# Window attention: bias added into SBUF, one subtraction of four on GpSimd, value products as 64-row tiles in the first quarter

## The diff under test

The bias addition writes its sum to the SBUF tile `e` instead of back to PSUM; the maximum and the subtraction then work on `e`. The subtraction of quarter 1 is done by GpSimd. The scores of quarter `q` now wait for the bias addition of `q - 2`. The value products of a row are made in quarter 0, as 16 products over 64 rows each, into the score banks of buffer 0; ACT copies one half out in quarter 0, DVE the other in quarter 1, and the scores of quarter 2 wait for both. GpSimd gathers the windows one quarter later.

```diff
 # GpSimd
-                    pool.wait_ge(vt_mm, CREDIT + 2 * (BC + c + 1 - 2))
+                    pool.wait_ge(vt_mm, CREDIT + BC + c + 1 - 2)
...
+                def centre(c, q):
+                    by_head = e[:, q].rearrange("p w (h m) -> p w h m", m=WN)
+                    pool.wait_ge(maxed, CREDIT + BQ + 4 * c + q + 1)
+                    pool.tensor_tensor(by_head, by_head, mx[:, q % 2, :].rearrange("p (w h) -> p w h", w=2).unsqueeze(3)
+                                       .to_broadcast([P, 2, NH, WN]), ALU.subtract).then_inc(pool_centred, 1)
...
+                    if q == 1:
+                        centre(c, q)
                     if q == 3 and not is_first(c):
                         residual(k - (1 - j), (j + 1) % 2, c - 1)
-                    if q == 1 and not (isinstance(k, int) and k == NW - 1):
-                        stage(k + 1, j, c + 2)
                     if q == 2:
                         text_steps(k, 4 * j + 2)
+                    if q == 2 and not (isinstance(k, int) and k == NW - 1):
+                        stage(k + 1, j, c + 2)
 # TensorE
                 def k_product(j, c):
                     pe.wait_ge(staged, CREDIT + BC + c + 1)
-                    pe.wait_ge(vt_out, CREDIT + 2 * (BC + c))
+                    if c in (1, 2):
+                        pe.wait_ge(q_out, CREDIT + BC + c)
+                    elif c > 2:
+                        pe.wait_ge(proj_out, CREDIT + BC + c - 2)
...
-                def v_products(j, c, half_row, before):
-                    if half_row:
-                        pe.wait_ge(vt_out, CREDIT + 2 * (BC + c) + 1)
-                    elif before is not None:
-                        pe.wait_ge(proj_out, CREDIT + BC + before + 1)
-                    else:
-                        pe.wait_ge(q_out, CREDIT + BC + c + 1)
-                    for w in range(4):
-                        win = 4 * half_row + w
-                        m = pe.matmul(gp[0:2 * WN, w * P:(w + 1) * P],
-                                      xw[:, j, win * 2 * WN:(win + 1) * 2 * WN], p["wv"],
-                                      start=True, stop=True)
+                def v_products(j, c):
+                    pe.wait_ge(biased, CREDIT + BQ + 4 * c + 1)
+                    for win in range(NW):
+                        for half in range(2):
+                            rows = slice(64 * half, 64 * half + 64)
+                            m = pe.matmul(scores[0:2 * WN, 0, half, win * C:win * C + C],
+                                          xw[rows, j, win * 2 * WN:(win + 1) * 2 * WN], p["wv"][rows, rows],
+                                          start=True, stop=True)
                     m.then_inc(vt_mm, 1)
 
                 def score(j, c, q):
...
-                    pe.wait_ge(centred, CREDIT + BQ + g + 1 - 2)
+                    pe.wait_ge(biased, CREDIT + BQ + g + 1 - 2)
+                    if q == 2:
+                        pe.wait_ge(vt_out, CREDIT + 2 * (BC + c + 1))
...
-                    if q == 0 and not is_first(c):
-                        v_products(j, c, 1, None)
...
                     elif ahead:
                         score(1 - j, c + 1, 0)
+                    if q == 0:
+                        v_products(j, c)
...
                     if behind:
                         values(jb, cb, qb)
-                    if q == 3 and ahead:
-                        v_products(1 - j, c + 1, 0, None if is_first(c) else c - 1)
 # ScalarE
-                def vt_copy(j, c, half_row):
-
-                    act.wait_ge(vt_mm, CREDIT + 2 * (BC + c) + half_row + 1)
+                def vt_copy(j, c):
+
+                    act.wait_ge(vt_mm, CREDIT + BC + c + 1)
                     act.wait_ge(pv_mm, CREDIT + 8 * (BC + c - 1))
                     for odd in range(2):
...
+                        m = act.activation(value_slots(j, 1, odd), value_rows(1, odd), ACT.Copy,
+                                           scale=core.paritymask[:, odd * HD:odd * HD + 1])
                     m.then_inc(vt_out, 1)
 
                 def exponential(c, q):
                     g = c * 4 + q
-                    act.wait_ge(centred, CREDIT + BQ + g + 1)
+                    if q == 1:
+                        act.wait_ge(pool_centred, CREDIT + BC + c + 1)
+                    else:
+                        act.wait_ge(centred, CREDIT + 3 * (BC + c) + (1, 1, 2, 3)[q])
...
-                    if q == 0 and not is_first(c):
-                        vt_copy(j, c, 1)
...
                         exponential(*quarter_before(c, q))
+                    if q == 0:
+                        vt_copy(j, c)
...
-                    if q == 3 and ahead:
-                        vt_copy(1 - j, c + 1, 0)
 # VectorE
                     dve.wait_ge(s_mm, CREDIT + BQ + g + 1)
-                    dve.tensor_tensor(sc, sc, p["bias"][:, kind:kind + 2, :], ALU.add).then_inc(biased, 1)
+                    dve.wait_ge(t_mm, CREDIT + BQ + g + 1 - 4)
+                    dve.tensor_tensor(e[:, q], sc, p["bias"][:, kind:kind + 2, :], ALU.add).then_inc(biased, 1)
+
+                def maximum(c, q):
+                    g = c * 4 + q
+                    dve.wait_ge(biased, CREDIT + BQ + g + 1)
+                    if q == 3:
+                        dve.wait_ge(pool_centred, CREDIT + BC + c + 1)
+                    dve.tensor_reduce(mx[:, q % 2, :].rearrange("p (w h) -> p w h", w=2),
+                                      e[:, q].rearrange("p w (h m) -> p w h m", m=WN), AX.X, ALU.max).then_inc(maxed, 1)
 
                 def centre(c, q):
...
+                    dve.tensor_tensor(by_head, by_head, mx[:, q % 2, :].rearrange("p (w h) -> p w h", w=2).unsqueeze(3)
                                       .to_broadcast([P, 2, NH, WN]), ALU.subtract).then_inc(centred, 1)
+
+                def vt_copy(j, c):
+                    dve.wait_ge(vt_mm, CREDIT + BC + c + 1)
+                    dve.wait_ge(pv_mm, CREDIT + 8 * (BC + c - 1))
+                    for odd in range(2):
+                        m = dve.tensor_scalar(value_slots(j, 0, odd), value_rows(0, odd),
+                                              core.paritymask[:, odd * HD:odd * HD + 1], None, ALU.mult)
+                    m.then_inc(vt_out, 1)
...
                     add_bias(k, c, q)
...
-                    centre(c, q)
+                    maximum(c, q)
                     if q % 2 == 0 and not is_first(c):
                         divide(c - 1, q // 2)
+                    if q == 1:
+                        vt_copy(j, c)
+                    else:
+                        centre(c, q)
```

More of the change, by code:

```diff
@@ L61 @@
     "mlp_down mlp_closed mlp_written at_staged at_k_masked at_resid at_zeroed at_q_mm at_q_out at_k_mm "
-    "at_k_out at_vt_mm at_vt_out at_scores at_biased at_maxed at_centred at_exped "
+    "at_k_out at_vt_mm at_vt_out at_scores at_biased at_maxed at_centred at_pool_centred at_exped "
     "at_summed at_inverted at_t_mm at_t_out at_pv at_o_out at_proj at_proj_out tx_step "
@@ L369, in attention @@
     s_mm, biased, maxed, centred, exped = s("at_scores"), s("at_biased"), s("at_maxed"), s("at_centred"), s("at_exped")
+    pool_centred = s("at_pool_centred")
     summed, inverted = s("at_summed"), s("at_inverted")
@@ L391, in attention, with value_slots, value_rows @@
         gp = core.ps(ctx, f"at{blk}_gp", [P, 512])
+        def value_slots(j, half, odd):
+            to = slice(16 + odd * HD, 16 + odd * HD + HD)
+            return vb[:, j, :, :].rearrange("p w (h d) -> p w h d", d=32)[:, :, 4 * half:4 * half + 4, to]
+        def value_rows(half, odd):
+            return scores[0:2 * WN, 0, half, :].rearrange("p (w h d) -> p w h d", w=NW, d=2 * HD)[:, :, :, odd * HD:odd * HD + HD]
         def schedule(emit_prep, emit_slot, finish, eng, unrolled=False):
@@ L618, in projection @@
                     else:
-                        pe.wait_ge(vt_out, CREDIT + 2 * (BC + NCH))
+                        pe.wait_ge(proj_out, CREDIT + BC + NCH - 2)
                     for half in range(2):
@@ L656, in prep @@
                     q_product(0, 0)
-                    v_products(0, 0, 0, None)
-                    v_products(0, 0, 1, None)
                     score(0, 0, 0)
@@ L813, in prep @@
                     q_copies(0, 0)
-                    vt_copy(0, 0, 0)
-                    vt_copy(0, 0, 1)
                 def quarter_before(c, q):
@@ L868, in add_bias @@
                     dve.wait_ge(s_mm, CREDIT + BQ + g + 1)
-                    dve.tensor_tensor(sc, sc, p["bias"][:, kind:kind + 2, :], ALU.add).then_inc(biased, 1)
+                    dve.wait_ge(t_mm, CREDIT + BQ + g + 1 - 4)
[7 more added lines that the diff above has]
+                                      e[:, q].rearrange("p w (h m) -> p w h m", m=WN), AX.X, ALU.max).then_inc(maxed, 1)
                 def centre(c, q):
                     g = c * 4 + q
[L874 to L878, removed]
```

(7 more changed lines are left out.)

## The computation

```python
qkv = (xw @ qkv_w.T + qkv_b).reshape(B_, 49, 3, 8, 8).transpose(2, 0, 3, 1, 4)
q, k, v = qkv[0], qkv[1], qkv[2]
attn = jnp.einsum('bhnd,bhmd->bhnm', q * 8 ** -0.5, k)
attn = attn + rpb[rpi].transpose(2, 0, 1)[None]      # + the mask of the shifted block
attn = jax.nn.softmax(attn, axis=-1)
o = jnp.einsum('bhnm,bhmd->bhnd', attn, v).transpose(0, 2, 1, 3).reshape(B_, 49, 64)
o = o @ proj_w.T + proj_b
```

## Baseline

| | |
|---|---|
| time, median of 3 runs | 1996.84 us (1996.11 to 1998.34) |
| profiled execution: own time, span | 1996.44 us, 1994.5 us |
| PE busy | 1620.8 us (81%) |
| DVE busy | 1355.7 us (68%) |
| ACT busy | 1348.5 us (68%) |
| POOL busy | 1293.0 us (65%) |
| first and last score matmul start | 86.3 and 702.9 us |

### Its profile

How to read it: one execution, slowest core, us unless ns; L and a number is a source line. 1 busy time by engine, 2 the same in 40 slices (tenths; PEclk the granted TensorE clock), 3 DMA queues, 4 the chain that set the end, 5 groups by cost and what they waited for, 6 DMA issues and landing times. The chain is left out here.

```text
span 1994.5 us, 43394 instructions
## 1 busy us (share of the span) xinstructions
PE 1620.8 (81%) x15064; PEld 646.9 (32%) x15064; DVE 1355.7 (68%) x1937; ACT 1348.5 (68%) x2690; POOL 1293.0 (65%) x1462
## 2 busy tenths in 40 slices
PE   6699997887999969867776777677776586599999
PEld 2255554224555522312221222222221122233332
DVE  4488885335888841498999999999999624422221
ACT  6588886665888866767766677677765377455555
POOL 4756662336676640389999999999999622255554
PEclk9899998998999989967677667777665699799999
DMA  2000000000000000256655566556655000255553
GB/s 77 4 6 5 8 5 3 1 1 5 8 6 8 3 2 1 53 130 134 143 120 117 134 136 133 116 124 133 137 126 115 22 0 1 48 114 124 112 117 82
DMA packets 61896, 130.36 MB, mean 65 GB/s; under 512 B 19264, under 2 KB 38528, under 8 KB 59392
## 3 DMA queue, kind: packets, MB, share of 16 engines
q1 hardware_dynamic: 61696, 127.73, 28.6%
HBM read 110.27 MB, written 17.44 MB: 64 GB/s over the span
## 5 line engine op out<-in xcount | busy, mean ns | idle before, releaser
L1449 POOL TENSOR_TENSOR mb_hc<-mb_hst,mb_crep 128x396 f32<-128x396 f32 x512 | 516.0, 1026 | 40.6 <-DVE mb_hst L1405 36.8
L1405 DVE TENSOR_TENSOR_SCAN mb_hst<-mb_da,mb_carry,mb_dr 128x396 f32<-128x396 f32 x448 | 465.3, 1039 | 0.0
L1269 ACT ACTIVATE mb_da<-mb_rep,a_t 128x396 f32<-128x396 f32 x512 | 304.6, 619 | 153.6 <-DVE mb_hst L1405 146.4
L1391 DVE TENSOR_TENSOR mb_dr<-mb_rep,mb_brep 128x396 f32<-128x396 f32 x512 | 287.6, 562 | 6.0 <-issue 5.9
L1219 PE MATMUL mb_ysum<-mb_hc,pack_mamba 128*32 128x396 f32 x1024 | 161.0, 713 | 109.8 <-POOL mb_hc L1449 109.3
L1649 ACT ACTIVATE me_hid<-me_ps,pack_moe 128x396 f32<-128x396 f32 x256 | 137.1, 587 | 124.9 <-PE me_ps L1586 124.9
L462 POOL TENSOR_TENSOR at_km<-at_kf,pack_base 128x784 f32<-128x784 f32 x128 | 192.3, 1513 | 44.1 <-ACT at_kf L707 42.8
L1637 POOL TENSOR_TENSOR me_xm<-y,me_spread 128x396 f32<-128x396 f32 x128 | 130.5, 1026 | 130.6 <-PE me_ps L1586 80.1
L1207 PE MATMUL mb_brep<-mb_bc,pack_mamba 32*128 32x396 f32 x256 | 157.2, 703 | 30.9 <-DVE mb_dr L1391 30.4
L869 DVE TENSOR_TENSOR at_scores<-at_scores,bias 128x784 f32<-128x784 f32 x128 | 125.5, 981 | 78.4 <-PE at_scores L557 75.9
L737 ACT ACTIVATE at_pt<-at_tp 98x512 f32<-98x512 f32 x256 | 137.4, 588 | 30.0 <-PE at_tp L569 29.9
(11 more groups left out here) (215 smaller groups left out, 3096.0 us busy)
## 6 DMA issues: line engine op xcount, KB each, us to landing
mb_rep<-dt_rows SPq DMA_DIRECT2D x128, 396.0 KB, 6.8
mb_crep<-c_rows SPq DMA_DIRECT2D x128, 198.0 KB, 8.4
me_spread<-c_rows SPq DMA_DIRECT2D x32, 792.0 KB, 8.1
dt_rows<-mb_dtu SPq DMA_DIRECT2D x32, 396.0 KB, 2.4
out_dram<-me_tok SPq DMA_DIRECT2D x32, 99.0 KB
tx_w<-txt_w_dram SPq DMA_DIRECT2D x12, 129.0 KB, 2.1
pack_swin<-swin_dram SPq DMA_DIRECT2D x2, 649.5 KB, 6.0
pack_mamba<-mamba_dram SPq DMA_DIRECT2D x1, 1040.5 KB, 8.6
```

The source lines that it names most:

```text
L1269: act.activation(da[:, g % DAB, :], rep[:, k % 2, w % 4, 0, :], ACT.Exp, scale=p["A"][:, w:w + 1]).then_inc(decay, 1)
L1391: dve.tensor_tensor(dr[g % DRB][:, :CH], rep[:, k % 2, w % 4, 1, :], brep[g4 % 2][:, :CH], ALU.mult).then_inc(driven, 1)
L1405: dve.tensor_tensor_scan(hst[:, g % HSB, :], da[:, g % DAB, :], dr[g % DRB][:, :CH], before, ALU.mult, ALU.add).then_inc(scanned, 1)
L1449: pool.tensor_tensor(hc[:, g % HCB, :], hst[:, g % HSB, :], crep[:, k % 2, w // 4, :], ALU.mult).then_inc(hc_done, 1)
```

## Measured

Run time went up by 0.95%.

The changed kernel takes 2016.41 us (2013.18 to 2021.85) beside 1997.59 us of the kernel before: ratio 1.0095, 95% interval 1.0066 to 1.0125. It is slower by 0.95%, where 1966 us was forecast.

What follows compares the result with a forecast made beforehand. TensorE was taken to bound the attention passes; saving 1.36 us in each of 32 rows gives 43 us, of which 70 to 75%, about 31 us, was kept: 1966 us, range 1948 to 1992.

Steps and rivals of the forecast that it cites:

- TensorE sets the pace: In both attention passes TensorE is the limit, busy 96.22 of 100 us at clock 1.00; DVE 82.49, ACT 81.99, POOL 64.51.
- the value products get cheaper by 1.36 us per row: On TensorE, 2.53 us of old value products and wait go, about 1.17 us comes; over 32 rows, 43 us.
- The 1.17 us: Forecast TensorE time per row for 32 passes of new value products, from 16 passes of same-shape transposes in about 0.58 us.
- the one gap per row: TensorE's only gap: the second half of the value products waits 0.43 us for ACT's copy out of the shared bank.
- DVE's loop with the copy in it: DVE work near 12.5 us per row plus about 1.2 us idle after the copy: 13.5 to 14, TensorE 13.9.
- The other side: Slower case (0.10): value copies between quarter 0 and 2 scores stall TensorE 1.5 us or more per row; near 2004 us.
- Operands in SBUF may save DVE a little: On DVE in the attention passes, operands in SBUF may save a little time; no size given.
- GpSimd has room: POOL, busy 64.51 of 100 us, can take one subtraction of 1.5 to 2 us per row.

## Looking back

### Why the prediction was wrong

**The main cause.** DVE's half of the value copy stands in its order behind the text scan and the maximum, and the scores of quarter 2 wait for it. In the twelve rows with a text scan TensorE stops there for 2.3 to 4.0 us (42.6 us over all rows), and behind many of these stops its granted clock falls. With the copy alone moved up, right behind the bias addition, the kernel took 1971.73 us instead of 2016.41: the 45 us are the cost of that place in the order, and without it the change would have been 1.3% faster than before instead of 0.95% slower.

**What made the stop long.** With the copy left in its place and all subtractions given back to DVE the kernel took 1979.90 us. So most of the cost of the place needs the subtraction on GpSimd. In the changed kernel GpSimd does a fourth of the subtractions (1501 ns each) ahead of its text steps, whose result the scan reads: the scan waited 11.3 us for it in 12 rows and took 1715 ns in the mean, against no such wait and 991 ns before. The scan before and in the changed kernel (both passes; busy us, mean ns, idle before, releaser):

```profile
L903 DVE TENSOR_TENSOR_SCAN tx_hs<-tx_coef,tx_xc 128x128 f32<-128x128 f32 x12 | 11.9, 991 | 0.0
```

```profile
L921 DVE TENSOR_TENSOR_SCAN tx_hs<-tx_coef,tx_xc 128x128 f32<-128x128 f32 x12 | 20.6, 1715 | 11.3 <-POOL tx_xc L491 11.3
```

The length of the scan is GpSimd's doing too. It reads two operands from SBUF, and in all six traces each scan starts during a masking on GpSimd and ends 0.28 us behind that masking's end. In the changed kernel it starts 0.08 us behind the masking's start and takes 1.72 us; with the copy moved up and all subtractions on DVE, ten of the twelve start 1.31 us behind it and take 0.48 us. The 991 ns of the kernel before, with its start 0.80 us behind, are held up as well.

The two causes work together, and what they give back must not be added: taking away either gives back 45 or 36.5 us, taking away both 45 (1971.38 us).

**The clock's share** is read from rows, as no run isolated it. Two rows with a text scan in the changed kernel, each taken from its key product to the next, with stops of 2.26 and 2.27 us, took 16.55 us at clock 1.00 and 18.07 us at a mean of 0.91. Their difference is 1.5 us. Windows of the second of these rows (us; busy and count of PE, PEld, DVE, ACT, POOL; clock; DMA; GB/s) show the stop, the work right behind it, and a stretch a little later:

```profile
241.90:244.16 2.26, 0.00 (x0) 0.03 (x1) 2.12 (x4) 1.94 (x4) 1.90 (x3) 1.00 0.00 0
244.16:245.80 1.64, 1.64 (x43) 0.91 (x45) 0.60 (x1) 0.00 (x0) 1.64 (x3) 1.00 0.00 0
246.65:249.28 2.63, 2.63 (x22) 1.39 (x19) 2.09 (x3) 1.79 (x4) 2.63 (x4) 0.51 0.00 0
```

The fall comes behind the stop, when TensorE already works again: the granted clock is 0.51 of 2.4 GHz over that stretch, its lower level of 1.2 GHz, and the transposes and the query product of that stretch take 1.09 and 1.67 us instead of 0.65 and 0.94. An equal stop in the other row brought no fall, and what decides it the runs do not show. So a stop of 2.3 us cost its row 1.9 us without the fall (16.55 less 14.64) and 3.4 us with it (18.07 less 14.64). Of the twelve long stops ten were followed by a fall. Eight of these lie in rows bounded by key products: five rows at a mean clock of 0.91, and three at 0.82 or 0.83, of which the first, with a stop of 2.26 us, took 19.32 us, 2.8 us more than the row at 1.00. At 1.5 and 2.8 us each, the eight rows lost some 16 us to the clock, an estimate. With all subtractions back on DVE eleven of the twelve stops were 0.9 to 1.4 us, and no fall came behind these. A short stop is no safeguard, though: with the copy moved up, one text row with a stop of 1.27 us took 17.03 us at a mean granted clock of 0.90.

Point by point:

- *TensorE sets the pace, and the value products get cheaper by 1.36 us per row.* The first half held in the steady rows without a text scan; the size was off. The 32 passes took 1.53 us, not 1.17, so products and wait together fell by 1.00 us; an undisturbed row went from 15.55 to 14.64 us. The 1.17 us were taken from the transposes of the same shape, which are quicker: their weight loads average 129 ns over both passes, those of the value products 163 ns. And the one gap per row that the prediction names was not the only one: rows with a text scan had a second, of 0.25 us.
- *DVE's loop with the copy in it stays at 13.5 to 14 us, close to TensorE's.* This is the step that failed. The loop was summed from DVE's mean busy time (82.49 us of 100, or 12.6 us of a row), in which the scan of every second row counts half and its wait for GpSimd not at all. For a row without a text scan it held: in the steady rows of this kind TensorE does not wait for the copy, and the copies, taken at about 0.45 us each where the row for ACT has 476 ns, took 473 ns. The text scan and its wait for GpSimd, which stand ahead of the copy in every second row of most of each pass, are in the order of DVE's steps as the kernel shows it, and were left out. In their place the runs showed stops of 2.3 to 4.0 us in those rows, which took 16.55 to 19.8 us instead of 14.64.
- *The other side: the copies stall TensorE by 1.5 us or more in each row.* The mechanism was named; slower was given one chance in ten, and 2004 us. It came as stops of 2.3 to 4.0 us in the 12 rows with a text scan instead of a stop in every row, and the clock made some of them dearer.
- *Operands in SBUF may save DVE a little.* They cost. With the bias addition, the maximum and the subtraction moved to SBUF, and nothing else, the kernel took 2014.36 us, 16 more than before. The subtraction reads two operands from SBUF, and where GpSimd works, it waits: started 0.06 us behind a masking of 1.51 us, it took 2.27 us, which is about the masking and then a subtraction; of the 41 subtractions of this kernel that start during a masking 38 end 0.83 us behind its end. Its mean went from 975 to 1255 ns over the changed kernel, so three subtractions cost DVE 120.5 us where four had cost 124.8. The maximum, with one operand, stayed at 966 ns.
- *GpSimd has room.* By its busy share, yes (64.51 us of 100); by the time at which it gets to its text steps, no. Before, it waited 26.3 us in all for ACT ahead of them, which was its slack; in the changed kernel that wait is gone, and DVE waits for GpSimd. The first of these text steps, before and after (both passes):

```profile
L473 POOL TENSOR_SCALAR tx_inv<-tx_inv 128x128 f32<-128x128 f32 x12 | 6.4, 529 | 26.3 <-ACT tx_coef L806 26.3
```

```profile
L487 POOL TENSOR_SCALAR tx_inv<-tx_inv 128x128 f32<-128x128 f32 x12 | 10.0, 833 | 1.0
```

The Trainium skill, page "SBUF — State Buffer", section "Who interferes with whom", says that a DVE instruction with two SBUF inputs contends with a GpSimd instruction that reads SBUF, that the one that starts second is blocked until the first ends, and that a tensor_reduce on trn2 never contends. The traces agree: 2.27 us for the subtraction that started 0.06 us behind the masking, 2.34 us for a masking that started 0.01 us behind a subtraction, and 966 ns in the mean for the maximum, in the changed kernel and with the SBUF part alone.

What the parts are worth, from these runs: the move to SBUF, all on DVE, +16 us; on top of it the new value products with the copy early, -43 us (which holds whatever of the 16 us they take away again); the fourth subtraction on GpSimd, 0 us; the copy behind scan and maximum, +45 us with that subtraction on GpSimd and +8.5 us without. The new value products without the move to SBUF were not tried.

### What to carry to other kernels

An instruction that another engine waits for belongs as early in its engine's order as its inputs allow; check what stands ahead of it in the rarest kind of iteration, not in the average one, and include the waits of those neighbours. Room by busy share is not room by time: look at how long the engine waits, today, ahead of the step that others need. And before operands move from PSUM to SBUF on DVE, look at what GpSimd does meanwhile.

### What the runs showed of the hardware

DVE instructions with two operands in SBUF (the subtraction, the scan) and GpSimd's hold each other up, in both directions. Behind a masking it is DVE that waits, as shown; here, with the SBUF part alone, it is GpSimd (start us, us, operation):

```profile
220.21 0.98 DVE L880 TENSOR_TENSOR at_e<-at_e,at_mx 128x784 f32<-128x784 f32 x1
220.22 2.34 POOL L462 TENSOR_TENSOR at_km<-at_kf,pack_base 128x784 f32<-128x784 f32 x1 [0.37 <-ACT at_kf L707]
```

The masking starts 0.01 us behind the subtraction and takes 2.34 us instead of 1.51. With that part alone, GpSimd's masking went from 1513 to 1761 ns in the mean, while DVE's subtraction went from 975 to 1188 ns. GpSimd's text clamp of 128x384 took 2106 ns in the changed kernel against 1501. DVE operations with an operand in PSUM and one in SBUF, as the bias addition, stayed at 968 ns in the changed kernel beside the same neighbour.
